# Four layer-norm normalisations inside a cross-attention loop, moved from VectorE to ScalarE

## The edit

The normalisations of steps LN_DN[5], LN_DN[7], LN_E and LN_E + 1 leave VectorE. ScalarE does them as activations `Identity(x * rstd + shift)`, one a tile, after its exponentials of steps 9, 15, 18 and 24. GpSimd forms `shift = -mean * rstd` with two operations. The statistics of successive norms use columns 0 to 3 and 4 to 7 in turn, with waits that guard their reuse. The row maximum of `x` for groups 0 and 1, which stood behind the normalisation in steps 18 and 24, stands in steps 20 and 26.

```diff
-XA_LN = {8: (LN_DN[5],), 11: (LN_DN[6],), 14: (LN_DN[7],), 17: (LN_E,), 23: (LN_E + 1,), 30: (LN_E + 2,)}
+XA_LN = {8: ((LN_DN[5], 4),), 11: ((LN_DN[6], 0),), 14: ((LN_DN[7], 4),), 17: ((LN_E, 0),), 23: ((LN_E + 1, 4),), 30: ((LN_E + 2, 0),)}
+ON_ACT = (LN_DN[5], LN_DN[7], LN_E, LN_E + 1)
...
                 pool.wait_ge(sem("ln_stat"), step + 1)
+                if step in ON_ACT:
+                    pool.tensor_scalar(shift[:, at:at + n], mv[:, at:at + n, 0], -1.0, None, ALU.mult)
...
-                for step in XA_LN.get(n, ()):
-                    ln_power(step, 4)
+                for step, at in XA_LN.get(n, ()):
+                    if step in (LN_DN[7], LN_E + 1):
+                        pool.wait_ge(sem("ln_d2"), 3 if step == LN_DN[7] else 4)
+                    ln_power(step, 4, at)
+                    if step in ON_ACT:
+                        pool.wait_ge(sem("ln_rstd"), step + 1)
+                        pool.tensor_tensor(shift[:, at:at + 4], shift[:, at:at + 4], rstd[:, at:at + 4], ALU.mult).then_inc(sem("ln_shift"), 1)
...
+            def x_norm(i, g, at):
+
+                act.wait_ge(sem("ln_shift"), i + 1)
+                for j in range(4):
+                    xv = X[:, 4 * g + j, :]
+                    ins = act.activation(xv, xv, ACT.Identity, bias=shift[:, at + j:at + j + 1], scale=rstd[:, at + j:at + j + 1])
+                return ins
...
                 if n + AHEAD < UX:
                     numer(n + AHEAD)
+                if n == 9:
+                    x_norm(0, 2, 4).then_inc(sem("ln_d2"), 1)
+                if n == 15:
+                    x_norm(1, 3, 4).then_inc(sem("ln_d2"), 1)
+                if n == 18:
+                    x_norm(2, 0, 0).then_inc(sem("xa_n"), 1)
+                if n == 24:
+                    x_norm(3, 1, 4).then_inc(sem("xa_n"), 1)
                 if m in (1, 2) and g >= 1:
                     o_evac(g - 1, m - 1)
...
             def xa_stats(g):
                 dve.wait_ge(sem("xa_y"), 2 * g + 2)
-                x_stats(g)
+                if g >= 1:
+                    dve.wait_ge(sem("ln_shift"), g + 1)
+                x_stats(g, 4 * (g % 2))
+
+            def xa_top(g):
+                if g < 2:
+                    dve.wait_ge(sem("xa_n"), g + 1)
+                else:
+                    link(x_norm(LN_E + g, g))
+                dve.tensor_reduce(xmax[:, 4 * g:4 * g + 4], X[:, 4 * g:4 * g + 4, :], AX.X, ALU.max,
+                                  apply_absolute_value=True).then_inc(sem("ln_e"), 1)
...
-                       7: lambda: (conv_out(3), x_stats(2)), 9: lambda: x_norm(LN_DN[5], 2).then_inc(sem("ln_d2"), 1),
-                       10: lambda: conv_stats(3), 11: lambda: conv_affine(3, 0), 12: lambda: conv_affine(3, 1), 13: lambda: x_stats(3),
-                       14: lambda: residual(0, 0), 16: lambda: x_norm(LN_DN[7], 3).then_inc(sem("ln_d2"), 1),
-                       15: lambda: residual(0, 1), 17: lambda: xa_stats(0), 18: lambda: xa_norm(0),
-                       22: lambda: residual(1, 0), 23: lambda: (residual(1, 1), xa_stats(1)), 24: lambda: xa_norm(1),
-                       28: lambda: residual(2, 0), 29: lambda: residual(2, 1), 30: lambda: xa_stats(2), 31: lambda: xa_norm(2)}
+                       7: lambda: (conv_out(3), x_stats(2, 4)),
+                       10: lambda: conv_stats(3), 11: lambda: conv_affine(3, 0), 12: lambda: conv_affine(3, 1), 13: lambda: (dve.wait_ge(sem("ln_shift"), 1), x_stats(3, 4)),
+                       14: lambda: residual(0, 0), 
+                       15: lambda: residual(0, 1), 17: lambda: xa_stats(0), 20: lambda: xa_top(0),
+                       22: lambda: residual(1, 0), 23: lambda: (residual(1, 1), xa_stats(1)), 26: lambda: xa_top(1),
+                       28: lambda: residual(2, 0), 29: lambda: residual(2, 1), 30: lambda: xa_stats(2), 31: lambda: xa_top(2)}
```

## The program it belongs to

```python
def _layernorm(x, axis=-1, eps=1e-05):
    m = jnp.mean(x, axis=axis, keepdims=True)
    v = jnp.var(x, axis=axis, keepdims=True)
    return (x - m) / jnp.sqrt(v + eps)
...
# L1_attn: causal convolution, gelu, projection, its own layer norm with gamma and beta
out = jnp.dot(jax.nn.gelu(out, approximate=False), W_proj.T) + b_proj
return _layer_norm(x + out, gamma, beta)
...
x = _layernorm(x + _L1_attn_ref(x, ...), axis=-1)              # "LN_DN" steps 5 and 7: groups 2 and 3
x = _layernorm(x + _L1_xattn_ref(x, ctx_1024, ...), axis=-1)   # "LN_E" steps 0 and 1: groups 0 and 1
x = _layernorm(x + _L1_ffn_ref(x, ...), axis=-1)
# _L1_xattn_ref: 16 heads of 16, softmax over the 77 context tokens
# _L1_ffn_ref quantises x by max(abs(x)) over all of x
```

## Baseline

| | before |
|---|---|
| time, median of 3 | 819.36 us (818.97 to 822.05) |
| the profiled execution's own time | 822.18 us |
| its span | 820.5 us |
| busy TensorE (matmul) | 720.7 us, 88% |
| busy ScalarE | 552.2 us, 67% |
| busy VectorE | 529.3 us, 65% |
| busy GpSimd | 197.8 us, 24% |
| granted TensorE clock, mean | 0.950 of full |
| the loop, first to last row minimum | 510.2 to 634.6 us |

### One profiled run, no edit

How to read it: one execution, slowest core, us unless ns; L and a number is a source line. 1 busy time by engine, 2 the same in 40 slices (tenths; PEclk the granted TensorE clock), 3 DMA queues, 4 the chain that set the end, 5 groups by cost and what they waited for, 6 DMA issues and landing times.

```text
span 820.5 us, 10712 instructions
## 1 busy us (share of the span) xinstructions
PE 720.7 (88%) x3774; PEld 394.6 (48%) x3774; DVE 529.3 (65%) x1215; ACT 552.2 (67%) x971; POOL 197.8 (24%) x232
## 2 busy tenths in 40 slices
PE   4999999899999998999959999678898999992496
PEld 2652222112222227888858887444454744440385
DVE  4694646925223217495458659868976687988886
ACT  3659999999999991653122343586786533798991
POOL 1561142201010003021373113454553200000012
PEclk9899999999999999999989999869998999997698
DMA  7312113122363240230606000002000000000002
GB/s 193 122 26 44 35 26 86 31 66 48 69 193 83 61 121 1 103 103 2 205 0 206 1 1 0 1 0 77 6 34 1 1 0 1 0 1 0 0 26 77
DMA packets 57373, 42.12 MB, mean 51 GB/s; under 512 B 36866, under 2 KB 54120, under 8 KB 57192
## 3 DMA queue, kind: packets, MB, share of 16 engines
q1 hardware_dynamic: 57176, 41.31, 18.1%
q10 hardware_dynamic: 144, 0.13, 0.1%
HBM read 28.59 MB, written 4.46 MB: 40 GB/s over the span
## 4 chain that ended last, share of the span: by engine, by line
PE 60%; ACT 19%; DVE 14%; issue 4%; SPq 1%; DMA 1%; POOL 1%; POOLq 0%; DVEq 0%; ACTq 0%
ACT arena L627 12%; PE banks L1599 8%; PE banks L2139 7%; PE banks L1897 7%; PE banks L1910 6%; PE banks L2147 5%; PE banks L1585 4%; PE banks L1569 3%; PE banks L1759 2%; PE banks L1924 2%; PE banks L1983 2%; DVE arena L1429 2%; PE banks L2027 2%; ACT arena L830 1%; PE banks L1996 1%
## 5 line engine op out<-in xcount | busy, mean ns | idle before, releaser
L627 ACT ACTIVATE arena<-banks 128x1024 f32<-128x1024 f32 x256 | 239.9, 1045 | 8.3 <-PE banks L1599 6.1
L1599 PE MATMUL banks<-arena 128*32 128x512 f32 x1024 | 137.2, 608 | 4.2 <-DVE arena L1091 4.0
L1585 PE MATMUL banks<-arena 64*128 64x512 f16 x512 | 86.6, 385 | 9.0 <-ACT arena L627 5.8
L2139 PE MATMUL banks<-arena 128*128 128x512 f32 x192 | 83.1, 593 | 1.1 <-DVE arena L1445 0.9
L743 ACT ACTIVATE arena<-banks,arena 128x77 f32<-128x77 f32 x256 | 59.3, 366 | 24.5 <-DVE arena L1351 24.5
L388 POOL TENSOR_SCALAR arena<-arena 128x2 f32<-128x2 f32 (+1 forms) x38 | 11.0, 289 | 260.8 <-DVE arena L1017 260.8
L1585 PEld LDWEIGHTS banks<-arena 64*128 64x128 f16 x512 | 20.8, 93 | 108.3 <-ACT arena L627 96.8
L2147 PE MATMUL banks<-arena 128*128 128x256 f32 x192 | 44.4, 396 | 26.8 <-ACT arena L851 26.8
L701 ACT ACTIVATE arena<-banks,arena 128x256 f32<-128x256 f32 x64 | 26.9, 471 | 53.0 <-PE banks L1897 53.0
L1022 DVE TENSOR_SCALAR arena<-arena 128x256 f32<-128x256 f32 x96 | 45.2, 524 | 22.9 <-POOL arena L390 22.9
L2139 PEld LDWEIGHTS banks<-arena 128*128 128x128 f32 x192 | 36.2, 190 | 47.4 <-issue 43.4
(11 more groups left out here) (253 smaller groups left out, 1299.6 us busy)
## 6 DMA issues: line engine op xcount, KB each, us to landing
arena<-in_L_ffn_w SPq DMA_DIRECT2D x16, 1024.0 KB, 7.5
w_kept<-arena SPq DMA_DIRECT2D x3, 768.0 KB, 3.7
arena<-w_kept SPq DMA_DIRECT2D x3, 768.0 KB, 4.7
arena<-in_x SPq DMA_DIRECT2D x4, 512.0 KB, 8.4
out_x<-arena SPq DMA_DIRECT2D x3, 512.0 KB, 2.9
arena<-in_L_ffn_b SPq DMA_DIRECT2D x1, 1024.0 KB, 8.5
arena<-in_L_ffn_w_gate SPq DMA_DIRECT2D x1, 768.0 KB, 7.4
arena<-in_L_ffn_w_up SPq DMA_DIRECT2D x1, 768.0 KB, 9.2
```

Of the source, the lines that this page charges most:

```text
L627: act.activation(PT[kt % 2][:, half], PS[:, 2 * (n % 3):2 * (n % 3) + 2, :], ACT.Exp, scale=DH ** -0.5 / QK_UP ** 2).then_inc(sem("exp_don ...
L1585: mm = pe.matmul(bank(2 * (n % 3) + h), KT[u % 2][64 * h:64 * h + 64, P * kt:P * kt + P], QT[u % 2][64 * h:64 * h + 64, 512 * half:512 * h ...
L1599: mm = pe.matmul(PS[32 * j:32 * j + 32, 6, :], VS[w][:, kt, h, :], PT[kt % 2][:, half, h, :], start=(kt == 0), stop=(kt == TB - 1))
L2139: mm = pe.matmul(bank(2 + n % 4), (wgT if n < IC * G4 else wuT)[:, k, P * c:P * c + P], XT[:, k, 512 * g:512 * g + 512], start=(k == 0), s ...
```

## Expected

The limit was taken to change hands: VectorE around 565 and in 575 to 586 us, TensorE nearly full from 586 to 614. Terms -1 + 1 - 1.3 gave -1.3 us, so 818.0 us, range 815.0 to 821.3.

## Measured

About level: a run takes 0.35% less time than it did.

The changed kernel takes 816.82 us (median of 20 runs, 814.34 to 819.07), the kernel before 819.37 us (20 runs). The ratio is 0.9965, with a 95% interval of 0.9951 to 0.9979: a small gain, 2.55 us by the medians, clear of noise and within half a per cent.

What follows compares the result with a forecast made beforehand.

Steps and rivals of the forecast that it cites:

- The fourth normalisation: Step 24: minimum ahead of 624.22 us comes 3 us sooner, ScalarE's own 1.2 us precedes the exponentials, leaving -1.3 us.
- The second and third: At 586 to 600 us: ScalarE gets 2.4 us more, third stands ahead of the value evacuation; costs about 1 us.
- The first: At 582 us: VectorE gains 2.3 us or more, ScalarE's 1.2 us and waiting sums take back half; about -1 us.
- The size of the new work: ScalarE's sixteen 128x256 activations: 1.2 us for four, 4.8 us in all; one such from PSUM took 0.38 us.
- The strongest way to the other side: ScalarE limits all four places, no VectorE time returns, 4.8 us lengthen the path: 824 us; chance of slower 0.12.

## Looking back

### Why the prediction was right in its outcome and wrong in its steps

The change made the kernel 0.35% faster (816.82 against 819.37 us, ratio 0.9965, interval 0.9951 to 0.9979). The forecast was 818.0 us, a gain of 1.3 us, with no change beyond half a per cent as the likeliest outcome. The outcome was that one, with a gain of 2.55 us, twice the forecast. That the sum came this near was luck in part: its errors went against each other, and the largest term had another cause. In what follows, places in the loop are told by the row minimum that VectorE takes of each step's scores, and a lead or a loss is the difference of its start before and after, counted from the first row minimum of the same trace. Such differences are good to about 0.4 us between two kernels, and better from one row minimum to a later one.

**The main cause was not in the sum.** The gain comes from TensorE's granted clock in one stretch of some 7 us, 628.5 to 635.5 us of the trace before. Before, TensorE pauses for 0.85, 0.45 and 1.39 us just ahead of the output matmuls of step 27; the granted clock falls to 0.50, 1.2 GHz, and those eight matmuls take 3.78 us. After, ScalarE's exponentials behind row minimum 28 no longer wait 2.56 us for VectorE, the pauses are 1.25 and 0.76 us, the clock stays at 2.4 GHz, and the same matmuls take 1.99 us. From their start to the next row minimum of the scores, the trace has 5.15 us before and 2.76 after, 2.39 us less. At the start of these matmuls the changed kernel is still 1.11 us behind, and at the last row minimum it is 1.28 us ahead. With nothing moved and twelve transposes of the identity, whose result nobody reads, put into the pauses, the kernel took 814.42 us where the kernel before took 817.84, ratio 0.9957: the clock alone is worth as much as the change. Why the clock fell with the one set of pauses and not with the other stays open, since it also stayed up behind a single pause of 1.94 us elsewhere in the changed kernel. The Trainium skill, page "TensorE: Matmul & The Clock Gate", section "What's actually happening", says that the throttled state is the default and that activity releases it; the trace agrees as far as it goes, since with the pauses filled the granted clock stayed at 1.00 where it had fallen to 0.50.

**The fourth normalisation: forecast -1.3 us, found -3.1 us.** The term named the right place and mechanism up to a point: the minimum ahead of the waiting exponentials did come 3.2 us sooner (with this normalisation alone moved), and ScalarE's new work did take most of it back. By the start of the output matmuls only 0.55 us were left, 0.74 when counted from row minimum 27 (again with it alone moved). The clock added 2.39 us, and the forecast had read no clock behind 625 us. With the fourth alone on ScalarE, its row maximum two steps later, the kernel took 813.72 us against 817.84, ratio 0.9953: all of the gain.

**The second and third: forecast to cost about 1 us, found +1.8 us.** The reading was that ScalarE had 12.24 us of work in 14.00 and that the third would stand ahead of an evacuation that TensorE waits for. It does, but the two took 4.2 us of ScalarE and not the 2.4 us of the forecast: TensorE waits 1.15 us behind the second and 1.94 us behind the third, both for ScalarE. These 3.1 us are offset in part by another, earlier fall of the clock, at 587.65 us before (four score matmuls in 1.40 us, after in 0.79), which the change also avoids and which is worth 1.5 us. This fall stands in all five traces in which the first three normalisations are on VectorE and in none of the three others; the forecast did not read it, though its own row of 586 to 600 us has a granted clock of 0.88. With the third placed behind that evacuation, the loop ends 0.74 us sooner (0.92 us between the two traces, of which 0.18 us lies ahead of the place).

**The first: forecast -1 us, found -0.3 us.** Counted from row minimum 10, VectorE led by 2.1 us at 13 and by 0.3 us at 16, since it had to wait 1.24 us for ScalarE's exponentials, now behind the new activations, before it could sum them. With the first three moved and the fourth not, the kernel took 817.87 us against 817.84, ratio 1.0009: three quarters of the moved work brought nothing.

**The size of the new work.** The estimate was 1.2 us for four activations, taken from an evacuation of the same shape in 0.38 us that reads PSUM and has neither a scale nor a bias of its own per row. Four took 2.1 us, 0.62 us each, little less than VectorE's 2.23; so the sixteen took 8.4 us and not 4.8. The Trainium skill, page "ScalarE: Activation LUTs", section "What ACT_TABLE_LOAD costs", gives 186 ns plus 0.833 ns an element with immediate scale and bias, about 93 ns more for each per-row operand, and about 93 ns of overlap back to back; worked out from that page, an estimate of 585 ns for one and 2.06 us for four. The trace agrees: 583 to 647 ns for one and 2.07 to 2.11 us for four.

**A part was overlooked.** The row maxima of groups 0 and 1 also moved back two steps. The later place was named only as a part of the fourth term's 3 us. With the two maxima alone moved, and every normalisation on VectorE, the kernel took 815.95 us against 817.84, ratio 0.9975: nearly 2 us. In its trace 1.14 us of that is the earlier row minimum 28, and 0.74 us is the clock, which fell there too but recovered one group of matmuls sooner. So the maximum accounts for part of what the fourth term gained: from row minimum 27 to the last, 1.88 us with the maxima alone moved and 3.13 us with the fourth normalisation moved as well. The normalisation moved without its maximum was not run.

**The strongest way to the other side**, ScalarE as the limit in all four places and no VectorE time given back, for 824 us, was half true. ScalarE did become the limit, and at row minimum 30 the changed kernel is 2.2 us behind. It is the clock that turned this into a gain.

From the first row minimum to the end the traces differ by 2.27 us, 1.28 of them at the last row minimum. Of the 0.99 us behind it, 0.35 are the rest of the slow stretch (five weight transposes in 1.12 us before, 0.77 after). What the other 0.6 us are stays open; the six further kernels, with the same code there, took 185.06 to 185.56 us behind the last row minimum, between the 185.88 of before and the 184.89 of after.

### What to carry to other kernels

When work is moved between engines inside a tight pipeline, read the granted clock and TensorE's pauses behind the place, and not only who waits for whom: pauses of 2.7 us together were followed here by matmuls that lost another 2.39 us to the clock, and which pauses bring that about could not be told from their length. Try filling them first, since a dozen transposes gave as much here as the move of four normalisations. And cost a new instruction by a row with the same kinds of operands: an activation of 256 columns with per-row scale and bias took 0.62 us, where a plain one out of PSUM took 0.38.

### What was not expected of the hardware

- Useless matmuls made the kernel faster: twelve transposes, 1.70 us of TensorE time in its pauses, took 3.4 us off the whole, 2.39 of them seen in the loop.
- The loop's first eight row minima repeat to within 0.02 us from trace to trace, while its start varies by 4.9 us (505.22 to 510.15 us) with the same code ahead of it. Two spans alone would have put 3.3 us down to the change that are not its own.
- A fall of the clock does not have one price. The same output matmuls behind the same last pause of 1.39 us took 3.78, 3.63 and 3.02 us in three kernels: the one before, the one with only the row maxima moved and the one with only the first three normalisations moved.
- The longer pause is not the one that costs. The clock fell behind pauses of 0.24 and 1.39 us and behind one of 1.82 us, and stayed up behind one of 1.94 us, where eight transposes then took 1.07 us.
